# Order of the attention's ramp and steady part, with the first head's maxima ahead of the top-k and preparation in three value banks

## The chip, the cores and the metric

The kernel runs as one program on all 8 cores of one Trainium2 chip, two dies of four cores. Four cores share a sequence of 1024 tokens, each with its own run of tokens; the cores exchange nothing. The metric is the device time in microseconds of the slowest core. Engines are called by the names of the profile: PE (TensorE), ACT (ScalarE), DVE (VectorE), POOL (GpSimd) and SP (SyncE, which issues most transfers).

## What is computed

One block: layer norm, latent attention with three branches, a residual, and then two layers of local attention and feed-forward. The part that the change touches is the attention:

```python
nq = rms(x @ w_cq) ; q = concat(nq @ w_dq_nope, rope(nq @ w_dq_rope))      # 16 heads, 32 + 64
ckv = rms(x @ w_ckv)
a1 = softmax(q @ k1.T, causal) @ v1      # k1, v1 from ckv, k_rope shared by all heads
scores = (x @ w_imp)[..., 0]
idx = sort(top_k(scores, 32))            # 32 tokens of the whole sequence
a2 = softmax(q @ ks.T) @ vs              # ks, vs from x[idx] @ w_selk, x[idx] @ w_selv
a3 = softmax(q @ kw.T, causal) @ vw      # kw, vw from x @ w_wink, x @ w_winv
out = (g0 * a1 + g1 * a2 + g2 * a3) @ w_proj      # g = softmax of (x @ w_gate) over its mean
```

Behind it come two layers of windowed attention (8 heads, window 64) and a gated feed-forward, which the change leaves as they are.

## The kernel before

Each core computes 384 query rows (`NQ`) against 1024 key slots (`T`, eight tiles of 128, `KT`). The program has three parts, each a block that all engines leave together: `prepare`, `latent_attention` and `later_layers`.

`prepare` normalises the tokens on DVE (`statistics`, `normalise`), turns them on PE (`yT`), forms the latents (`z`, `zq`), their roots, the values `V` (`values` on PE, `values_out` on ACT, through banks 0 and 7 by turns), the rounded parts of keys and weights (`yTh`, `wkh` on ACT; `yTl`, `wkl` on POOL) and the keys of branch 1, which all heads share (`kH1`, `kL1`). Every float32 operand of the scores is split into a rounded part (H) and a rest (L), and a product is three matmuls. At its end PE runs eight matmuls whose output nobody reads, `PREP_FILLERS`.

`latent_attention` walks one list, `STEPS`, on every engine; each engine does its share of every step. PSUM's six lower banks are a ring of three pairs; bank 6 gathers a head's output (`OUT`), bank 7 the projection (`ACC`). A step with a third number takes a pair of that number and waits until the pair's last reader is done. The steps of a head `u` are:

- `q`, `k`: project its queries and keys; `qr`, `kr`: rotate them on DVE (four instructions each); `qh`, `kh`: round them on ACT (`qH`, `kHw`); `ql`, `kl`: the rests on POOL (`qL`, `kLw`).
- `mx a j`: scores of branch `a` and query tile `j` for their maxima, read by DVE; six a head. `mt`: turns the six columns of maxima into rows, which ACT copies and SP puts into the queries' extra row by DMA.
- `S i`: scores of key tile `i` for both branches, exponentials on ACT (`pr`), masks and sums on POOL. `W m`: output of two tiles. `den`, `fin`, `wp`: denominators, division, projection.
- `b2s`, `b2m`, `b2t`, `b2p`: the selected branch, four heads at a time, in the slots named by `SELECTED`.

The one-time steps are `ynT`, `imp` (scores of importance), `top`, `cand`, `pick`, `need`, `back`, `kept`, `keep`, `rank`, `sel` (top-k by rounds of eight maxima on DVE, with two small transfers, `cand` and `back`, and the selected tokens by one-hot matmuls), `selv`, `selk`, `selr` (the selected values and keys, and their rotation on DVE), `gate`, `wvo` (eight copies on ACT into `wp`), `wps` (scales `wp` by the gate on DVE) and `selw`. `filler n m` is `m` matmuls into `OUT` whose result nobody reads.

The order is written out by hand: `RAMP` gives the first steps, then `SLOT` is repeated with the head number shifted, and `LATE` puts single steps into given slots. A step such as `(-1, "W 2")` means head `s - 1` in slot `s`.

## Time and profile before

| | |
|---|---|
| median of 3 runs | 491.06 us (490.58 to 492.14) |
| the profiled execution | 490.93 us |
| its span, slowest core (core 2) | 488.9 us |
| spans of the 8 cores | 484.8 to 488.9 us |
| PE busy | 440.7 us (90%) |
| DVE busy | 354.3 us (72%) |
| POOL busy | 299.1 us (61%) |
| ACT busy | 279.0 us (57%) |

The span runs from the first instruction to the last. Times in the rows are microseconds from the span's start. Preparation takes the first 31 us, the attention goes to about 382 us, the rest are the two later layers. The granted clock is given as a share of 2.4 GHz; 0.50 is 1.2 GHz. Where an engine was idle, the profile names what ended the wait.

### The profile page before, as it was taken

The numbers are of one execution on the slowest core, as the hardware profiler recorded it, in microseconds if no ns is written. First come the engines' busy times: TensorE is split into PE (matmuls) and PEld (weight loads), VectorE is DVE, ScalarE is ACT, GpSimd is POOL, SyncE is SP. The second block draws the span as 40 slices with busy tenths as digits, with TensorE's granted clock in tenths as the row PEclk, the third lists the DMA queues.
The fourth block names the chain that finished last, engine by engine and source line by source line (L and its number), as shares of the span: only waits on it lengthen the run. The fifth ranks groups of instructions, "written<-read, shape, count | busy, mean of one in ns | idle before, by whom it ended". The sixth has DMA issues, their size and how long they took to land. (4 is left out here: it accounts for less than half of the span.)

```text
span 488.9 us, 8402 instructions; the slowest of 8 cores (484.8 to 488.9 us)
## 1 busy us (share of the span) xinstructions
PE 440.7 (90%) x2818; PEld 322.6 (66%) x2818; DVE 354.3 (72%) x711; ACT 279.0 (57%) x581; POOL 299.1 (61%) x276
## 2 busy tenths in 40 slices
PE   1798989899999999999999999999988887898896
PEld 1466768666776677676776777776765555774486
DVE  5965975878878867868868778678512369859974
ACT  2665025457466565574673755655544538888954
POOL 1141216787897887987877878889877492004110
PEclk9999957999999999999999999999999989999998
DMA  7930000000000000070000000000000220001100
GB/s 203 188 103 15 0 2 0 2 1 2 2 2 0 2 2 22 1 231 6 1 6 5 2 6 1 7 6 0 7 6 2 54 54 1 1 2 32 23 1 16
DMA packets 14252, 12.46 MB, mean 25 GB/s; under 512 B 4758, under 2 KB 11936, under 8 KB 14148
## 3 DMA queue, kind: packets, MB, share of 16 engines
q1 hardware_dynamic: 13716, 11.45, 9.7%
q10 hardware_dynamic: 496, 0.49, 0.4%
q8 instruction: 23, 0.38, 0.3%
q14 instruction: 17, 0.14, 0.1%
HBM read 10.38 MB, written 0.20 MB: 22 GB/s over the span
## 5 line engine op out<-in xcount | busy, mean ns | idle before, releaser
L854 POOL TENSOR_TENSOR psum<-psum,pr 128x712 f32<-128x712 f32 (+1 forms) x96 | 142.1, 1481 | 12.8 <-ACT pr L781 2.1
L888 DVE TENSOR_REDUCE mneg<-ps 128x1 f32<-128x768 f32 (+2 forms) x96 | 102.9, 1086 | 37.7 <-PE ps L607 37.6
L781 ACT ACTIVATE pr<-ps 128x712 f32<-128x712 f32 (+2 forms) x128 | 88.9, 695 | 64.3 <-PE ps L625 61.1
L835 POOL TENSOR_TENSOR kLw<-kx,kHw 96x1024 fp32r<-96x1024 f32 x16 | 38.6, 2410 | 30.7 <-ACT kHw L767 23.1
L623 PE MATMUL ps<-qL,kH 96*128 96x356 f32 (+1 forms) x128 | 48.7, 381 | 2.1 <-ACT mT L772 1.0
L641 PE MATMUL ps<-pr,V 128*32 128x356 f32 (+2 forms) x256 | 48.1, 440 | 0.0
L641 PE MATMUL ps<-pr,cN 128*32 128x356 f32 (+2 forms) x256 | 48.1, 440 | 0.0
L623 PEld LDWEIGHTS ps<-qL,kH 96*128 96x128 f32 x128 | 24.4, 191 | 31.2 <-issue 26.1
L749 ACT ACTIVATE kx<-ps 32x1024 f32<-32x1024 f32 x16 | 16.3, 1017 | 43.9 <-PE ps L596 43.9
L625 PE MATMUL ps<-qH,kHw 98*128 98x356 f32 (+1 forms) x128 | 41.1, 321 | 0.0
L623 PE MATMUL ps<-qL,kHw 96*128 96x356 f32 (+1 forms) x128 | 40.7, 318 | 0.0
L625 PE MATMUL ps<-qH,kH 98*128 98x356 f32 (+1 forms) x128 | 40.6, 318 | 0.0
L624 PE MATMUL ps<-qH,kLw 96*128 96x356 f32 (+1 forms) x128 | 40.6, 317 | 0.0
L624 PE MATMUL ps<-qH,kL 96*128 96x356 f32 (+1 forms) x128 | 40.5, 316 | 0.0
L845 POOL TENSOR_SCALAR_AFFINE_SELECT pr<-pr 128x256 f32<-128x256 f32 (+1 forms) x48 | 20.1, 419 | 20.4 <-ACT pr L781 20.4
L893 DVE TENSOR_TENSOR tO<-ps,rD 128x356 f32<-128x356 f32 x16 | 8.5, 529 | 31.9 <-ACT rD L787 31.9
L832 POOL TENSOR_TENSOR qL<-qx,qH 96x384 fp32r<-96x384 f32 x16 | 16.0, 1001 | 25.1 <-ACT qH L757 25.1
L869 DVE TENSOR_TENSOR ps<-ps,cs 64x384 f32<-64x384 f32 (+1 forms) x32 | 28.5, 891 | 1.1
L1354 POOL TENSOR_TENSOR f_xb<-f_x,b 128x128 f32<-128x128 f32 x6 | 3.2, 534 | 40.8 <-DVE f_x L1443 28.6
L851 POOL TENSOR_TENSOR psum<-pr 128x712 f32<-128x712 f32 x16 | 27.4, 1716 | 0.3 <-issue 0.3
L607 PE MATMUL ps<-causalr,identr 128*128 128x256 f32 x96 | 27.4, 286 | 0.0
L1350 POOL TENSOR_TENSOR f_turned<-f_turned,f_sines 128x512 f32<-128x512 f32 x12 | 15.1, 1266 | 18.5 <-DVE f_sines L1394 18.5
(291 smaller groups left out, 1144.7 us busy)
## 6 DMA issues: line engine op xcount, KB each, us to landing
wqkv<-in_w_qkv SPq DMA_DIRECT2D x1, 1536.0 KB
f_vO<-f_vN SPq DMA_DIRECT2D x10, 128.0 KB, 2.3
x<-in_x SPq DMA_DIRECT2D x4, 256.0 KB, 7.5
wk<-in_w_wink SPq DMA_DIRECT2D x1, 768.0 KB, 12.2
wselk<-in_w_selk SPq DMA_DIRECT2D x1, 768.0 KB, 6.0
w<-in_w SPq DMA_DIRECT2D x1, 682.0 KB
wq<-in_w_q SPq DMA_DIRECT2D x1, 576.0 KB, 11.8
cs<-in_cos_slots SPq DMA_DIRECT2D x1, 512.0 KB, 12.9
```

The costliest lines, as they stand in the source:

```text
L607: pe.matmul(A[:, 1, w - 2 * P:w], K["identr"][:], K["causalr"][:], start=False, stop=True).then_inc(full[k], 1)
L623: pe.matmul(o, kH[a][kb][0:QK, keys], qL[a][b][:, lo:], start=True, stop=False)
L624: pe.matmul(o, kL[a][kb][:, keys], qH[a][b][0:QK, lo:], start=False, stop=False)
L625: mm = pe.matmul(o, kH[a][kb][:, keys], qH[a][b][:, lo:], start=False, stop=True)
L641: mm = pe.matmul(ps[row:row + 32, OUT, lo:NQ], lhsT, pr[(KT * u + i) % NPR][:, a, lo:], start=(m == 0), stop=(m == KT // 2 - 1))
L781: act.activation(pr[(KT * u + i) % NPR][:, :, lo:], pair(k)[:, :, lo:NQ], ACT.Exp).then_inc(free[k], 1)
L835: pool.tensor_tensor(kLw[u % KEYS_AHEAD][:], kx[0:QK, :], kHw[u % KEYS_AHEAD][0:QK, :].bitcast(F32), ALU.subtract).then_inc(S("kLw_done"), 1)
L845: pool.affine_select(out=d, in_=d, pattern=[[0, 2], [1, at + P - lo]], compare_op=ALU.is_ge, fill=0.0, base=lo - at, channel_multiplier=-1 ...
L851: pool.tensor_tensor(psum[u % 2][:, :, lo:], pr[KT * u % NPR][:, :, lo:], tile[:, :, lo:], ALU.add).then_inc(S("summed"), 1)
L854: pool.tensor_tensor(psum[u % 2][:, :, lo:], psum[u % 2][:, :, lo:], tile[:, :, lo:], ALU.add).then_inc(S("summed"), 1)
L869: dve.tensor_tensor(A[BOTH], A[BOTH], cos, ALU.mult).then_inc(S(name + "_terms"), 1)
L888: dve.tensor_reduce(mneg[:, QT * a + j:QT * a + j + 1], pair(k)[:, :, 0:w], AX.XY, ALU.max, negate=True).then_inc(free[k], 1)
```

## The change

It does these things:

- In preparation: `values` use three banks (0, 7 and 4); five blocks of values stand early, not six; `wqnT` goes through bank 1; ACT rounds `yTh` earlier and so POOL does `yTl` ahead of `wkl`; DVE does the last four `normalise` behind `kL1`; the eight fillers are gone; two loads of `wp` (256 KB each) move from preparation to the beginning of the attention's transfers, and `wps` waits for them.
- `RAMP` is another order: `kr 0` and the maxima of head 0 stand among the rounds of the top-k, `S 0 0` to `S 0 3` ahead of `keep`, and `gate`, `wvo`, `wps` and `selr` stand in it where before `gate`, `wps`, `selw` and `selr` were placed by `LATE`. It holds 68 filler matmuls in 11 groups, before 50 in 6.
- `PAIR_FILLERS` puts 4, 3 and 7 matmuls ahead of `sel`, `selv` and `selk` into the pair that these are about to fill.
- `SLOT` is another order, and `SELECTED` has slot 6 in place of 7.

```diff
--- before.py
+++ after.py
@@ -92,7 +92,8 @@
 def prepare(nc, ins, K, late, ps, S):
     NT = 2 * KT
     CH = 4
-    EARLY = 6
+    EARLY = 5
+    VALUE_BANKS = (0, 7, 4)
     with ExitStack() as ctx:
         def sb(name, shape, dt=F32):
             return ctx.enter_context(nc.sbuf_tensor(name, shape, dt))
@@ -141,7 +142,7 @@
             (K["res"][:], ins["x_own"].rearrange("(t p) c -> p t c", p=P)),
             (late["wproj4"][:], w_proj.rearrange("(g p) c -> p g c", p=P)),
 
-            (wp[32:64, :, :], w_proj.rearrange("(h d) c -> d h c", d=VD)), (wp[96:128, :, :], w_proj.rearrange("(h d) c -> d h c", d=VD)),
+            
             (late["iota"][:], ins["iota"]), (late["cs2"][:], ins["cos_ranks"]),
         ]
         SMALL, WEIGHTS = 16 * len(small), 16 * len(weights)
@@ -236,12 +237,12 @@
                 for r in range(4):
                     rows = slice(32 * r, 32 * r + 32)
                     dve.tensor_copy(dst[rows, :, rows], ps[rows, 6, P * n:P * (n + 1)].rearrange("p (g d) -> p g d", g=QUADS)).then_inc(S("diag"), 1)
-            normalise(3)
 
             for c in range(2):
                 keys = slice(BANK * c, BANK * (c + 1))
                 dve.wait_ge(S("kH1"), c + 1)
                 dve.tensor_tensor(K["kL1"][:, keys], kx1[0:QK, keys], K["kH1"][0:QK, keys].bitcast(F32), ALU.subtract).then_inc(S("kL1"), 1)
+            normalise(3)
 
         @block.gpsimd
         def _(pool):
@@ -255,13 +256,13 @@
             pool.affine_select(out=late["tri"][:], in_=late["tri"][:], pattern=[[1, P]], compare_op=ALU.is_ge, fill=0.0, base=0,
                                channel_multiplier=-1).then_inc(S("tri"), 1)
 
-            pool.wait_ge(S("zk"), 1)
-            pool.wait_ge(S("wkh"), 1)
-            pool.tensor_tensor(K["wkl"][:, 0:H * QK], wk[:], K["wkh"][:, 0:H * QK].bitcast(F32), ALU.subtract).then_inc(S("wkl"), 1)
             for c in range(2):
                 keys = slice(BANK * c, BANK * (c + 1))
                 pool.wait_ge(S("yTh"), c + 1)
                 pool.tensor_tensor(K["yTl"][:, keys], yT[:, keys], K["yTh"][:, keys].bitcast(F32), ALU.subtract).then_inc(S("yTl"), 1)
+            pool.wait_ge(S("zk"), 1)
+            pool.wait_ge(S("wkh"), 1)
+            pool.tensor_tensor(K["wkl"][:, 0:H * QK], wk[:], K["wkh"][:, 0:H * QK].bitcast(F32), ALU.subtract).then_inc(S("wkl"), 1)
             pool.memset(late["wimp"][:], 0.0).then_inc(S("importance_cleared"), 1)
             pool.wait_ge(S("importance_cleared"), 1)
             pool.wait_ge(S("small_loaded"), SMALL)
@@ -291,30 +292,33 @@
 
             def values_out(t):
                 act.wait_ge(S("v_full"), t + 1)
-                act.activation(V[:, t, :], ps[:, 7 * (t % 2), :], ACT.Copy).then_inc(S("v"), 1)
+                act.activation(V[:, t, :], ps[:, VALUE_BANKS[t % 3], :], ACT.Copy).then_inc(S("v"), 1)
 
             for c in range(2):
                 root_of_variance(c)
             for g in range(2):
                 act.wait_ge(S("yT_full"), g + 1)
                 act.activation(yT[:, BANK * g:BANK * (g + 1)], ps[:, g, :], ACT.Copy).then_inc(S("yT"), 1)
-            for c in range(2, 4):
-                root_of_variance(c)
+            root_of_variance(2)
+            for c in range(2):
+                keys = slice(BANK * c, BANK * (c + 1))
+                act.wait_ge(S("yT"), c + 1)
+                act.activation(K["yTh"][:, keys], yT[:, keys], ACT.Copy).then_inc(S("yTh"), 1)
+            root_of_variance(3)
             act.wait_ge(S("lat_copied"), KT // 2)
             act.activation(sqk[:], z[:, :, 0:KVL], ACT.Square).then_inc(S("squares"), 1)
             act.wait_ge(S("latq_copied"), QT)
             act.activation(sqq[:], zq[:], ACT.Square).then_inc(S("squares"), 1)
             act.wait_ge(S("weightsT"), 1)
-            act.activation(wqnT[:].rearrange("p g l -> p (g l)"), ps[:, 7, 0:QUADS * QL], ACT.Copy).then_inc(S("wqnT"), 1)
+            act.activation(wqnT[:].rearrange("p g l -> p (g l)"), ps[:, 1, 0:QUADS * QL], ACT.Copy).then_inc(S("wqnT"), 1)
+            values_out(0)
             act.wait_ge(S("msq"), 2)
             inverse_root(msq[:], ln_msq[:], rrms[:], "rrms", 0)
-            for c in range(2):
-                keys = slice(BANK * c, BANK * (c + 1))
-                act.activation(K["yTh"][:, keys], yT[:, keys], ACT.Copy).then_inc(S("yTh"), 1)
-            values_out(0)
+            values_out(1)
+            values_out(2)
             act.wait_ge(S("key_weights_loaded"), 16)
             act.activation(K["wkh"][:, 0:H * QK], wk[:], ACT.Copy).then_inc(S("wkh"), 1)
-            for t in range(1, EARLY):
+            for t in range(3, EARLY):
                 values_out(t)
             act.wait_ge(S("small_loaded"), SMALL)
             for c in range(2):
@@ -356,20 +360,22 @@
                 for g in range(QUADS):
                     pe.transpose(ps[:, 6, P * n + KVL * g:P * n + KVL * (g + 1)], w[:, P * g:P * (g + 1)], ident[0:KVL, 0:KVL])
             for g in range(QUADS):
-                mm = pe.transpose(ps[:, 7, QL * g:QL * (g + 1)], wqn[:, P * g:P * (g + 1)], ident[0:QL, 0:QL])
+                mm = pe.transpose(ps[:, 1, QL * g:QL * (g + 1)], wqn[:, P * g:P * (g + 1)], ident[0:QL, 0:QL])
             mm.then_inc(S("weightsT"), 1)
 
             def values(t):
                 if t == 0:
                     pe.wait_ge(S("value_weights_loaded"), 16)
-                    pe.wait_ge(S("wqnT"), 1)
-                if t >= 2:
-                    pe.wait_ge(S("v"), t - 1)
-                pe.matmul(ps[:, 7 * (t % 2), :], yT[:, P * t:P * (t + 1)], wwinv[:], start=True, stop=True).then_inc(S("v_full"), 1)
+                if t == 2:
+                    pe.wait_ge(S("latq_copied"), QT)
+                if t >= 3:
+                    pe.wait_ge(S("v"), t - 2)
+                pe.matmul(ps[:, VALUE_BANKS[t % 3], :], yT[:, P * t:P * (t + 1)], wwinv[:], start=True, stop=True).then_inc(S("v_full"), 1)
 
             for t in range(EARLY):
                 values(t)
 
+            pe.wait_ge(S("wqnT"), 1)
             pe.wait_ge(S("zk"), 1)
             pe.wait_ge(S("latq_copied"), QT)
             for t in range(KT):
@@ -388,9 +394,6 @@
             mm.then_inc(S("abs_full"), 1)
             for t in range(EARLY, KT):
                 values(t)
-            pe.wait_ge(S("yTh"), 2)
-            for _ in range(PREP_FILLERS):
-                pe.matmul(ps[:, 4, :], K["yTh"][:, 0:P], K["yTh"][:, 0:BANK], start=True, stop=True)
 
 
 
@@ -401,37 +404,40 @@
 NQX = 8
 AHEAD = 3
 KEYS_AHEAD = 2
-SELECTED = [3, 7, 9, 15]
+SELECTED = [3, 6, 9, 15]
 AFTER = 6
-PREP_FILLERS = 8
 
 
 
 
 
 SLOT = [
-    (-1, "S 6", 0), (-1, "S 7", 2), (1, "kl"), (-1, "b2m", 1), (-1, "W 2"), (0, "S 0", 0), (0, "S 1", 2), (1, "kh"), (1, "mx 0 0", 0), (2, "q", 1),
...
+    (-1, "S 6", 0), (-1, "W 1"), (-1, "S 7", 2), (-3, "b2p"), (0, "S 0", 0), (1, "kl"), (-1, "b2m", 1), (0, "S 1", 2), (1, "mx 0 0", 0), (1, "kh"),
...
 ]
 
 
 
 
 RAMP = [
-    ("qr 0",), ("q 0", 1), ("ynT 0", 2), ("filler 0 6",), ("imp 0", 1), ("top 0 0",), ("top 0 1",), ("top 0 2",), ("ql 0",), ("wvo 0", 0), ("filler 1 16",), ("k 0", 0), ("top 0 3",),
...
+    ("qr 0",), ("q 0", 0), ("ynT 0", 2), ("kr 0",), ("k 0", 1), ("ql 0",), ("kl 0",), ("filler 0 10",), ("mx 0 0 1", 2), ("filler 1 7",), ("imp 0", 1), ("qh 0",), ("top 0 0",),
...
 ]
 
 LATE = [
-    (3, 1, "wps 0"), (1, 27, "gate 0", 0), (2, 24, "selw 0", 1), (1, 1, "selr 0"),
+    (1, 7, "selw 0", 1),
 ]
+
+
+PAIR_FILLERS = {("sel", 0): 4, ("selv", 0): 3, ("selk", 0): 7}
 
 
 def named(text):
@@ -548,6 +554,8 @@
             sp.dma_start(kx[QK:, :], ins["key_rows"]).then_inc(S("key_rows"), 16)
             sp.dma_start(late["wselv"][:], ins["w_selv"]).then_inc(S("selected_value_weights"), 16)
             sp.dma_start(late["wselk"][:], ins["w_selk"]).then_inc(S("selected_key_weights"), 16)
+            for rows in (slice(32, 64), slice(96, 128)):
+                sp.dma_start(wp[rows, :, :], ins["w_proj"].rearrange("(h d) c -> d h c", d=VD)).then_inc(S("output_weights"), 16)
             before.clear(sp)
             each = -(-len(later) // (H - AFTER))
             for step in STEPS:
@@ -581,6 +589,8 @@
                     k, n = PLACE[step]
                     wait_past(pe, free[k], n)
                     A = pair(k)
+                for _ in range(PAIR_FILLERS.get(step, 0)):
+                    pe.matmul(A[:, 0, :], K["wkh"][:, 0:P], K["yTh"][:, 0:BANK], start=True, stop=True)
                 if op == "filler":
 
                     for _ in range(step[2]):
@@ -917,6 +927,7 @@
 
                     wait_read(dve, "wvo", 0)
                     dve.wait_ge(S("scales"), 4)
+                    dve.wait_ge(S("output_weights"), 32)
                     dve.tensor_scalar(wp[:], wp[:], late["scale"][:, 0:1], None, ALU.mult).then_inc(S("output_scaled"), 1)
                 elif op == "top":
```

The order on DVE from the search for the threshold (`left`) to `kept` and the first rotation of keys (`kt`, `kx`). Before:

```order
L949 SCALAR_TENSOR_TENSOR left<-left,sel_s 1x256
L958 MATCH_REPLACE sel_d<-needles,score 8x128
L958 MATCH_REPLACE sel_d<-needles,sel_d 8x128 x3
L961 TENSOR_TENSOR kept<-sel_d,score 8x128
L888 TENSOR_REDUCE mneg<-ps 128x1
L964 COPY keptT<-ps 128x8
L866 TENSOR_TENSOR kt<-ps,cs 32x1024
```

After, at the same place:

```order
L960 SCALAR_TENSOR_TENSOR left<-left,sel_s 1x256
L911 TENSOR_SCALAR gl<-ps 128x3
L913 TENSOR_REDUCE gm<-gl 128x1
L915 TENSOR_SCALAR ge<-gl,gm 128x3
L917 TENSOR_REDUCE gs<-gx 128x1
L919 RECIPROCAL gr<-gs 128x1
L921 TENSOR_SCALAR gate<-gx,gr 128x3
L925 TENSOR_TENSOR scale<-gate,cols 32x1 x4
L876 TENSOR_TENSOR kt<-ps,cs 32x1024
L877 TENSOR_TENSOR kt<-ps,cs 32x1024
L879 TENSOR_TENSOR ps<-ps,cs 64x1024
L882 TENSOR_TENSOR kx<-ps,kt 64x1024
```

The gate and `kr 1` moved between the threshold and `kept`; the rotation of head 0's keys, which came behind `kept`, moved ahead of the top-k.

The order on DVE at the third head's keys (`kx`) and the rotation of the selected keys (`K`, with `ka` and `kt`). Before:

```order
L866 TENSOR_TENSOR kt<-ps,cs 32x1024
L867 TENSOR_TENSOR kt<-ps,cs 32x1024
L869 TENSOR_TENSOR ps<-ps,cs 64x1024
L872 TENSOR_TENSOR kx<-ps,kt 64x1024
L993 TENSOR_TENSOR ka<-K,cs 64x512
L994 TENSOR_TENSOR kt<-K,cs 32x512
L995 TENSOR_TENSOR kt<-K,cs 32x512
L997 TENSOR_TENSOR K<-ka,kt 64x512
```

After:

```order
L931 TENSOR_SCALAR wp<-wp,scale 128x2048
L1004 TENSOR_TENSOR ka<-K,cs 64x512
L1005 TENSOR_TENSOR kt<-K,cs 32x512
L1006 TENSOR_TENSOR kt<-K,cs 32x512
L1008 TENSOR_TENSOR K<-ka,kt 64x512
L876 TENSOR_TENSOR kt<-ps,cs 32x1024
L877 TENSOR_TENSOR kt<-ps,cs 32x1024
L879 TENSOR_TENSOR ps<-ps,cs 64x1024
L882 TENSOR_TENSOR kx<-ps,kt 64x1024
```

`wps` and `selr` moved ahead of the rotation of the third head's keys.

The order on PE at the end of a slot that has a quarter of the selected branch: `k` (its last matmul), `b2s` (`qx,K`), `mt` (`ident,mneg`), `S 5`. Before:

```order
L596 MATMUL ps<-yTh,wkh 128x512
L716 MATMUL ps<-qx,K 32x384 x4
L612 MATMUL ps<-ident,mneg 6x128
L623 MATMUL ps<-qL,kH 128x356
L624 MATMUL ps<-qH,kL 128x356
```

After:

```order
L606 MATMUL ps<-yTh,wkh 128x512
L726 MATMUL ps<-qx,K 32x384 x4
L651 MATMUL ps<-pr,cN 32x356
L651 MATMUL ps<-pr,V 32x356
L651 MATMUL ps<-pr,cN 32x356
L651 MATMUL ps<-pr,V 32x356
L622 MATMUL ps<-ident,mneg 6x128
L633 MATMUL ps<-qL,kH 128x356
```

`W 0` of the slot's own head moved between `b2s` and `mt`, which take the same pair of banks.

## Rows read from the trace of the kernel before

**Rows 1.** Cores: span and mean granted clock, the slowest and the fastest.
```profile
core 0: 484.8 us, clock 0.982
...
core 2: 488.9 us, clock 0.975
```

**Rows 2.** Core 2 by stretch: length, busy PE, PEld, DVE, ACT, POOL, granted clock, DMA.
```profile
69.00:101.80 32.80, 29.49 (x172) 23.84 (x172) 25.49 (x28) 16.43 (x26) 21.67 (x17) 0.85 0.00 1
...
193.50:211.83 18.33, 18.18 (x122) 13.17 (x121) 13.88 (x16) 10.87 (x19) 15.94 (x13) 1.00 0.13 43
...
250.86:271.62 20.76, 20.12 (x139) 14.33 (x138) 16.73 (x21) 11.87 (x21) 15.92 (x13) 1.00 0.02 5
```

**Rows 3.** The same view of core 2, PE alone: busy, granted clock, DMA share, GB/s.
```profile
62.00:64.00 2.00, 2.00 (x5) 0.50 0.00 0
...
400.00:402.00 2.00, 2.00 (x6) 0.50 0.92 208
```

**Rows 4.** Timeline of core 2: `selk` on PE, `kh` of heads 2 and 3.
```profile
68.58 5.22 PE L703 MATMUL ps<-selT,wselk 128*96 128x32 f32 x32
94.09 1.06 ACT L767 ACTIVATE kHw<-kx 98x1024 fp32r<-98x1024 f32 x1 [3.22 <-DVE kx L872]
116.48 1.06 ACT L767 ACTIVATE kHw<-kx 98x1024 fp32r<-98x1024 f32 x1
```

**Rows 5.** Timeline of core 0: `selk` on PE, `kh` of head 3.
```profile
65.04 2.83 PE L703 MATMUL ps<-selT,wselk 128*96 128x32 f32 x32
111.81 1.06 ACT L767 ACTIVATE kHw<-kx 98x1024 fp32r<-98x1024 f32 x1
```

**Rows 6.** Timeline of core 2, end of preparation: start, length, engine, instruction.
```profile
24.28 4.25 DVE L180 TENSOR_SCALAR yn<-x,mv,rstd 128x128 f32<-128x128 f32 x4
28.84 2.41 PE L393 MATMUL ps<-yTh 128*128 128x512 f32 x8
29.59 1.07 ACT L294 ACTIVATE V<-ps 128x512 f32<-128x512 f32 x2
31.55 0.88 PE L576 MATMUL ps<-res,ident 128*128 128x384 f32 x2 [0.30 <-PEq L96]
```

**Rows 7.** Timeline of core 2, PE in the later layers.
```profile
399.11 0.68 PE L1182 MATMUL ps<-ident,f_turned 128*128 128x128 f32 x4 [2.28 <-POOL f_turned L1350]
```

**Rows 8.** Groups by line: busy, mean ns of one, idle before.
```profile
L888 DVE TENSOR_REDUCE mneg<-ps 128x1 f32<-128x768 f32 (+2 forms) x96 | 102.9, 1086 | 37.7 <-PE ps L607 37.6
...
L866 DVE TENSOR_TENSOR kt<-ps,cs 32x1024 f32<-32x1024 f32 x16 | 19.4, 1216 | 3.9 <-PE ps L596 2.6
```

**Rows 9.** Timeline of core 2 in the ramp.
```profile
37.38 1.16 PE L674 MATMUL ps<-wproj,wdv_diag 128*128 128x128 f32 x8
38.29 3.92 PE L587 MATMUL ps<-yTh,wkh 128*128 128x512 f32 x16
38.57 4.89 ACT L801 ACTIVATE wp<-ps 32x512 f32<-32x512 f32 x8 [3.18 <-PE ps L674]
42.02 0.42 DVE L941 MAX8 top<-sel_s 1x8 f32<-1x256 f32 x1 [1.86 <-DMA sel_s<-best]
64.61 0.37 PE L612 MATMUL ps<-ident,mneg 128*6 128x128 f32 x1
73.83 0.59 ACT L805 ACTIVATE K<-ps 96x512 f32<-96x512 f32 x1 [4.00 <-PE ps L703]
74.61 0.54 PE L623 MATMUL ps<-qL,kH 96*128 96x356 f32 x1
```

**Rows 10.** Timeline of core 2: last instruction of `selr`, first and last of `gate` on DVE.
```profile
96.47 1.11 DVE L997 TENSOR_TENSOR K<-ka,kt 64x512 f32<-64x512 f32 x1
108.94 0.16 DVE L901 TENSOR_SCALAR gl<-ps 128x3 f32<-128x3 f32 x1 [0.48 <-PE ps L670]
110.75 0.70 DVE L915 TENSOR_TENSOR scale<-gate,cols 32x1 f32<-32x1 f32 x4
```

**Rows 11.** Waits of core 2, whole span: in total, times, longest.
```profile
PEld ps L612 <- ACT sel_s L814: 3.9, 3, 1.5
```

19 rows, old and new, of tables (RAMP, SLOT) are left out of this document.

## The prediction

> **What bounds the kernel now.** I read the spans of the cores first [rows 1]: core 2 ends last at 488.9 us, core 0 ends 4.1 us sooner with the same program. The timed execution was 490.93 us, so 2.0 us lie outside the span. It stands 0.13 us under the median of the runs, 491.06, and I make the sum against 490.93.
>
> Then the stretches. In the steady part one head takes 18.33 us, of which TensorE is busy 18.18 and GpSimd 15.94 [rows 2]. TensorE sets that rate, and reordering can only remove its waits. A slot with a quarter of the selected branch takes 20.76 us. The ramp (31.5 to 101.8 us) is different: TensorE is busy there too, but much of it is filler and work at half speed. In 69.0 to 101.8 us its granted clock averages 0.85, and in 62 to 64 us it is 0.50, the 1.2 GHz level [rows 2, 3]. That is where the cores part. On core 2 the 32 `selk` matmuls ran inside the slow spell and took 5.22 us; on core 0 they took 2.83 us, and the keys of head 3 (`kHw`) start to be rounded at 111.81 us on core 0 against 116.48 on core 2 [rows 4, 5]. So the slowest core carries a penalty of 4.7 us at that point, and the time is the slowest core's.
>
> **Preparation.** Before, eight fillers on TensorE close it (28.84 to 31.25), and the attention's first matmul starts at 31.55. ScalarE's last two copies end at 30.66, and VectorE's last four `normalise` took 4.25 us beside GpSimd's subtractions, ahead of `kL` [rows 6]. After: no fillers, two 256 KB loads of `wp` fewer on SyncE's queue, value blocks in three banks, so that TensorE and ScalarE wait less for one another, and `normalise(3)` last. Laying ScalarE's same instructions one behind another in the new order I get its end at about 29.1 us instead of 30.66, and VectorE's at 29.5 to 29.8. I take an attention start of 30.0, a gain of **1.5 us**; ends: 0 (VectorE blocked as before at the end) and 2.5 (ScalarE's end sets it). Against this edit speaks the row of the 4.25 us itself: four small instructions stretched over GpSimd's subtractions, and the change moves `yTl` to about 14.3 to 16.9 us, beside `normalise(2)`. I charge 1.1 us to VectorE's chain for that and have it in the 30.0. The Trainium skill, SBUF — State Buffer, section Who interferes with whom, says that a VectorE instruction in a two-port mode and a GpSimd instruction exclude each other for a whole instruction. The trace agrees: 4.25 us for four such instructions beside GpSimd's. By that rule the sum would be the one I have.
>
> The same edit takes the eight fillers away that stood ahead of the attention. By my order TensorE has nothing from about 27.4 to 30.0 us. The trace shows what a like gap did: after an idle of 2.28 us before 399.11 the granted clock was 0.50 in 400 to 402 us [rows 3, 7]. Whether a gap does it differs from core to core, as the selection shows [rows 4, 5], but one core in eight is enough. Cost: if the first 3.5 us of matmuls, up to `k 0`, run at half speed, half of that is lost, which is **+1.7 us** on the path (ends 0 and +3.5). The Trainium skill, TensorE: Matmul & The Clock Gate, section What's actually happening, says that the idle default is the throttled clock and that activity lifts it. By that rule alone the sum would be what I took; nothing of it enters the numbers.
>
> **The ramp.** I placed the new order instruction by instruction with durations of rows: `kr` is four times 1.22 us, a maximum about 1.09 us [rows 8], sixteen fillers 3.92 us, thus 0.245 each, `wvo`'s eight copies 4.89 us on ScalarE, a small transfer 1.86 us of waiting [rows 9]. Times from the attention's first matmul, at full clock, in brackets what core 2 had before: top-k starts at 11.2, since `kr 0` and one maximum stand ahead of it, its candidates are read from 19.1 on (10.5), `mt 0` is at 20.5 (33.1) and `S 0 0` at 26.3 (43.1) [rows 9]. So head 0's scores start nearly 17 us sooner. But little of that lasts. VectorE goes on with the gate (2.5 us, 108.94 to 111.45 [rows 10]), `kr 1` (4.9) and only then `kept`, which ends at 35.3. Keep, rank, four maxima and the one-hot follow; `sel` ends near 47.2, `selk` near 55.6 (42.2, [rows 4]). Then `K`'s copy 0.6 [rows 9], `selr` 3.5 (from the end of `kx` at 94.1 to 97.58 [rows 4, 10]) and `kr 2` 4.9 stand in a row, so head 2's keys are rounded from 64.6 on (62.5, [rows 4]). Ahead of that `kl 2` and `ql 2` hold back GpSimd's last sums of head 0: GpSimd, ready at 50, waits to 61. From there the new ramp is lighter: `selr`, the gate and `wps` (VectorE) are done, and head 3's rounding comes 19.2 us later where it took 22.4 [rows 4]. That gives 83.8 us from the attention's start instead of 84.9, **-1.1 us**. I put its error at 2.5 us either way. The fillers are hidden: of 68 in the ramp nearly all stand where a bank pair is still being read; what they would cost uncovered is 0.245 us each.
>
> The 17 us therefore turn into one: the third head's keys are next late, behind selection, `selr` and `kr 2` on VectorE.
>
> **After the ramp.** `selw` (a matmul group like `wvo`'s, 1.16 us [rows 9]) leaves slot 2 and is placed where TensorE waits anyway: **-1.1 us**. The later load of `wp` costs nothing: it is wanted 50 us later. In the steady slot TensorE has the same matmuls and the same number of changes between single-pass and multi-pass groups (six), so 18.3 us stay. Only the turn of the maxima differs: in three slots it waited in all 3.9 us for ScalarE's copy of `b2s` [rows 11], and now `W 0` stands between them (about 1 us each, thus -3); against it `b2t` now stands right ahead of `mx 0 2` on the same pair, about +0.7 each, thus +2. Net **-1.0 us**, ends -3.5 and +3.5 (0.3 us on each of twelve slots). In the tail `den` now stands ahead of `W 3`, but GpSimd's sums set that: 0.
>
> **Sum**: -1.5 + 1.7 - 1.1 - 1.1 - 1.0 = -3.0 us, so 490.93 - 3.0 = **487.9 us**. This supposes that the clock holds through the selection: seven groups of small matmuls now have 14 fillers and maxima among them.
>
> **Rivals.** (1) The clock falls in the selection all the same, on at least one core. Place: between `rank` and `selk`. There some 14 us of TensorE's work, the 14 fillers with it, is the path; part of it overlaps ScalarE's `wvo`. Priced like core 2 against core 0 [rows 4, 5] it costs 4.7 us, so **492.6 us**, slower than before; it decides as soon as `selk` runs at 5.2 instead of 2.8 us on one core. For it: before, the spell began at 61 us behind just such small matmuls although 19 fillers stood a little earlier. Against: the new fillers stand directly at them. (2) The steady order loses 0.3 us a slot, because a pair is asked for before its reader is done (`b2t`, or `S 0` before the row of maxima has landed, where I find only 0.5 us of room). Twelve slots, +3.6: **491.5 us**, no change. (3) The change does not do what it says: head 0's maxima come earlier, but `kr 2` ends 2.5 us later than I placed it, and all is even at head 3: **490.4 us**. (4) The start stays at full clock (1.7) and the steady order removes the small wait in every slot as well (2.2 more): **484.0 us**.
>
> **How the numbers follow.** My forecast has 0.50 with its own range 484.8 to 489.6 at nine in ten; (1) 0.18; (2) 0.11; (3) 0.09; (4) 0.12. A measurement of this kernel tells about 0.3%, 1.5 us, from no change. Faster: 0.47 of the forecast, all of (4), a little of (3): 0.61. Within: 0.21. Slower: 0.18. The range runs from under (4) to over (1)'s centre: 483.3 to 493.0.
>
> **What would show it.** Right: the attention starts at 30 us; `S 0 0` near 56 to 58 us; `selk` under 3 us on all cores; head 2's keys rounded near 94 to 97 us, so no earlier than before; a wait of about 12 us on GpSimd ahead of `ql 2`; the steady slot at 18.3; spans of the cores closer together. Wrong: a granted clock of 0.50 between 70 and 90 us (rival 1); steady slots over 18.5 us (rival 2); `kr 2` ending before 90 us, which would mean that VectorE's row of work is shorter than I laid it.

## The result and the profile after

| | before | after |
|---|---|---|
| median | 491.06 us | 486.25 us (485.88 to 486.58) |
| ratio to before, 95% interval | | 0.9877 (0.9838 to 0.9916) |
| the profiled execution | 490.93 us | 486.58 us |
| its span, slowest core | 488.9 us (core 2) | 484.6 us (core 7) |
| spans of the 8 cores | 484.8 to 488.9 us | 478.9 to 484.6 us |
| PE, DVE, POOL, ACT busy | 440.7, 354.3, 299.1, 279.0 us | 441.3, 349.8, 296.7, 277.6 us |

The kernel became 1.2% faster by the ratio, 4.8 us by the medians: 486.25 us, where 487.9 was forecast. It had 4 runs. Executions in which one die ran slowly as a whole, its cores at a mean granted clock down to 0.81, are left out of all medians and ratios here. The cores of the changed kernel (the view answers to [rows 1]):

```profile
core 0: 480.2 us, clock 0.996
core 1: 484.1 us, clock 0.986
...
core 6: 478.9 us, clock 0.999
core 7: 484.6 us, clock 0.986
```

The clock is higher than before on all of them, but the cores do not end closer together: 5.7 us lie between core 6 and core 7. I read core 7, the slowest, against core 2 of before, and core 6 where the clock matters.

**Preparation.** Timeline of core 7, start and length in us, answering to [rows 6]:

```profile
15.26 1.88 DVE L181 TENSOR_SCALAR yn<-x,mv,rstd 128x128 f32<-128x128 f32 x4
...
26.64 1.55 ACT L295 ACTIVATE V<-ps 128x512 f32<-128x512 f32 x3
...
27.03 1.40 DVE L181 TENSOR_SCALAR yn<-x,mv,rstd 128x128 f32<-128x128 f32 x4
...
28.75 0.88 PE L584 MATMUL ps<-res,ident 128*128 128x384 f32 x2 [1.26 <-PEq L97]
```

The last four `normalise` take 1.40 us instead of 4.25, since POOL is not beside them with its long subtraction. ACT ends at 28.2, DVE at 28.4, and the attention starts at 28.75. `normalise(2)`, whose first instruction now runs beside `yTl`, takes 1.88 us, 0.8 more than in the kernel before (core 2):

```profile
15.27 1.11 DVE L180 TENSOR_SCALAR yn<-x,mv,rstd 128x128 f32<-128x128 f32 x4
```

**Clock.** The windows of core 7 (length, busy PE, PEld, DVE, ACT, POOL, granted clock, DMA share, GB/s), which answer to [rows 2, 3]:

```profile
28.00:30.00 2.00, 1.25 (x4) 0.82 (x5) 0.43 (x2) 0.19 (x1) 0.00 (x0) 1.00 0.05 14
30.00:32.00 2.00, 2.00 (x14) 1.70 (x13) 1.61 (x3) 1.63 (x5) 0.00 (x0) 1.00 0.98 252
...
68.00:70.00 2.00, 2.00 (x9) 2.00 (x8) 0.66 (x1) 0.77 (x1) 2.00 (x2) 0.50 0.00 0
...
90.00:92.00 2.00, 0.98 (x5) 1.01 (x6) 1.93 (x3) 0.00 (x0) 1.39 (x2) 0.92 0.00 1
92.00:94.00 2.00, 1.77 (x7) 1.31 (x7) 0.77 (x1) 1.20 (x2) 0.06 (x1) 0.50 0.00 0
...
306.08:324.20 18.12, 18.12 (x123) 13.09 (x122) 13.86 (x16) 10.85 (x19) 15.95 (x13) 1.00 0.02 4
...
116.50:342.34 225.84, 223.38 (x1512) 161.77 (x1511) 173.18 (x195) 134.05 (x225) 191.19 (x156) 1.00 0.06 17
```

The start of the attention keeps 2.4 GHz. In the attention there are three short spells at 0.50 (1.2 GHz), at 68 to 71, at 92 to 98 and at 375 to 378 us; core 6 has none of them. (Below they are called by their ranges over all cores.) The steady slot takes 18.12 us instead of 18.33. From head 3's keys to head 15's (starts of `kLw` on POOL) it takes 225.84 us, before 229.37 on core 2.

**Selection and the keys of heads 2 and 3.** Core 7 first, then core 6:

```profile
81.45 2.82 PE L713 MATMUL ps<-selT,wselk 128*96 128x32 f32 x32
...
89.44 0.99 POOL L842 TENSOR_TENSOR qL<-qx,qH 96x384 fp32r<-96x384 f32 x1 [11.51 <-ACT qH L767]
...
91.02 0.40 PE L633 MATMUL ps<-qL,kH 96*128 96x356 f32 x1 [2.39 <-issue]
...
92.80 1.06 ACT L777 ACTIVATE kHw<-kx 98x1024 fp32r<-98x1024 f32 x1 [3.03 <-DVE kx L882]
...
115.31 1.05 ACT L777 ACTIVATE kHw<-kx 98x1024 fp32r<-98x1024 f32 x1
```

```profile
91.45 1.06 ACT L777 ACTIVATE kHw<-kx 98x1024 fp32r<-98x1024 f32 x1 [3.03 <-DVE kx L882]
...
111.47 1.05 ACT L777 ACTIVATE kHw<-kx 98x1024 fp32r<-98x1024 f32 x1
```

`selk` takes 2.82 or 2.83 us on all eight cores. From the attention's start head 2's keys come after 64.05 us on core 7 and 62.5 on core 6; head 3's come 22.5 us later on core 7 and 20.0 on core 6. So the slow core has lost 1.5 us in the spell at 68 to 71 us, ahead of head 2's keys, and 2.5 us in the one behind the idle of 2.39 us ahead of `S 1 0`.

So the 4.35 us between the two profiled executions divide as follows, core 2 before against core 7 after: start of the attention -2.80 (31.55 to 28.75); from there to head 3's `kHw` +1.63 (84.93 to 86.56); from there to its `kLw` +0.05; to head 15's -3.53; the rest +0.35 (141.91 to 142.26). In sum -4.30, and -4.35 with what lies outside the span.

### The profile page after: what moved, and what is told of

The parts are those of the page before. It is cut to its first block and busy times, and to the rows that moved or that the text cites. A ratio compares the mean times of both kernels' runs of the same rounds, so it can differ in the third digit from the quotient of the medians.

```text
span 484.6 us, 8462 instructions; the slowest of 8 cores (478.9 to 484.6 us)
## 1 busy us (share of the span) xinstructions
PE 441.3 (91%) x2842; PEld 321.7 (66%) x2842; DVE 349.8 (72%) x711; ACT 277.6 (57%) x581; POOL 296.7 (61%) x276
## 5 line engine op out<-in xcount | busy, mean ns | idle before, releaser
L898 DVE TENSOR_REDUCE mneg<-ps 128x1 f32<-128x896 f32 (+2 forms) x96 | 101.8, 1086 | 57.3 <-PE ps L617 57.0
L855 POOL TENSOR_SCALAR_AFFINE_SELECT pr<-pr 128x256 f32<-128x256 f32 (+1 forms) x48 | 18.6, 389 | 17.0 <-ACT pr L791 17.0
L617 PE MATMUL ps<-causalr,identr 128*128 128x256 f32 x96 | 27.4, 286 | 0.0
L634 PEld LDWEIGHTS ps<-qH,kL 96*128 96x128 f32 x128 | 24.6, 193 | 0.4 <-issue 0.3
L634 PEld LDWEIGHTS ps<-qH,kLw 96*128 96x128 f32 x128 | 24.7, 193 | 0.0
```

Source lines behind the costliest of these rows:

```text
L617: pe.matmul(A[:, 1, w - 2 * P:w], K["identr"][:], K["causalr"][:], start=False, stop=True).then_inc(full[k], 1)
L634: pe.matmul(o, kL[a][kb][:, keys], qH[a][b][0:QK, lo:], start=False, stop=False)
L898: dve.tensor_reduce(mneg[:, QT * a + j:QT * a + j + 1], pair(k)[:, :, 0:w], AX.XY, ALU.max, negate=True).then_inc(free[k], 1)
```

## The experiments

Every kernel of the experiments was timed in five rounds beside the kernel before; the changed kernel has its 4 runs of the first measurement alone. The experiments ran in three groups on three chips, and the kernel before took 492.39 us beside prep_alone, old_steady, no_pair_fillers and gap_fillers, 491.95 beside before_no_fillers, old_ramp, hold_clock and hold_clock_rank, and 492.44 beside the last four, where it had taken 491.06 beside the changed kernel. So kernels of different groups, and the changed kernel with any of them, are better compared by their ratios than by their medians. A spell hits some of the cores, so I give means over the cores of one profiled execution beside the time; the last column is the mean span over the cores of all runs. The stretches: **start**, the attention's first matmul; **ramp**, from there to head 3's `kLw`; **steady**, to head 15's `kLw`; **rest**, to the end.

| kernel | ratio to before (95%) | median us | start | ramp | steady | rest | mean span | mean span, all runs |
|---|---|---|---|---|---|---|---|---|
| before | | 491.06 | 30.96 | 84.45 | 229.36 | 141.76 | 486.52 | 487.46, 487.49, 487.65 by group |
| before_no_fillers | 0.9993 (0.9979 to 1.0008) | 491.64 | 30.32 | 85.82 | 229.36 | 141.64 | 487.14 | 487.14 |
| prep_alone | 0.9959 (0.9940 to 0.9978) | 490.65 | 28.57 | 86.05 | 229.38 | 141.49 | 485.49 | 485.61 |
| old_steady | 0.9958 (0.9937 to 0.9980) | 490.04 | 28.41 | 87.50 | 228.38 | 141.63 | 485.91 | 485.87 |
| old_ramp | 0.9971 (0.9947 to 0.9995) | 490.13 | 28.68 | 86.20 | 228.04 | 142.05 | 484.96 | 484.74 |
| old_ramp_fillers | 0.9923 (0.9896 to 0.9950) | 487.70 | 28.41 | 84.61 | 228.12 | 141.67 | 482.81 | 482.58 |
| selw_back | 0.9913 (0.9897 to 0.9930) | 488.21 | 28.69 | 85.50 | 227.84 | 142.06 | 484.09 | 484.41 |
| no_pair_fillers | 0.9896 (0.9870 to 0.9923) | 487.75 | 28.28 | 86.98 | 225.91 | 141.87 | 483.04 | 482.45 |
| **after** | 0.9877 (0.9838 to 0.9916) | 486.25 | 28.93 | 86.20 | 225.89 | 141.13 | 482.16 | 481.68 |
| gap_fillers | 0.9871 (0.9846 to 0.9896) | 486.54 | 28.38 | 85.04 | 225.91 | 142.48 | 481.81 | 481.76 |
| hold_clock | 0.9863 (0.9843 to 0.9883) | 485.33 | 28.32 | 84.35 | 225.94 | 141.95 | 480.56 | 480.57 |
| hold_clock_rank | 0.9858 (0.9841 to 0.9876) | 485.05 | 28.23 | 84.87 | 225.94 | 141.66 | 480.71 | 481.29 |
| hold_tail | 0.9823 (0.9804 to 0.9841) | 483.52 | 28.64 | 83.95 | 225.94 | 140.94 | 479.48 | 479.76 |
| hold_tail_start | 0.9826 (0.9808 to 0.9845) | 483.64 | 28.53 | 84.14 | 225.93 | 141.13 | 479.74 | 479.94 |

The steady stretch is the same within 0.3 us on all cores of a kernel; the ramp and the rest differ from core to core, by up to 6 us in old_ramp_fillers, as the spells at 0.50 fall. The one profile of the kernel before is a favourable one: its mean span is 486.52 us, where the means over many runs are 487.5 to 487.7.

### The preparation alone

```diff
 (the changed kernel, with)
-SELECTED = [3, 6, 9, 15]      # and the new RAMP, SLOT, LATE
+SELECTED = [3, 7, 9, 15]      # and the old ones
-PAIR_FILLERS = {("sel", 0): 4, ("selv", 0): 3, ("selk", 0): 7}
+PAIR_FILLERS = {}
```

> Only the change in preparation, with the old RAMP, SLOT, SELECTED and LATE. Theory (the gains add, preparation gives about 2.8 us and the start of the attention keeps its clock): attention's first matmul near 28.7 us instead of 31.55, time near 488.2 us. Rival (what preparation gives is waited away in the old ramp, or the first matmuls run at 0.50): 490 to 491.5 us, with the keys of head 3 rounded at the same time as before (about 116 us).

The attention starts 2.4 us sooner in the mean, and the time falls by 2.0 us (0.9959), the mean span over all runs by 1.9. So most of what preparation gives arrives. The median, 490.65 us, lies in the rival's range, but beside a kernel before that took 492.39; neither case was right. In the one profile the same old ramp takes 86.05 us instead of 84.45: `selk` ran at 5.2 us on six cores, in the profile of before on four. That is as much as the profiles of one kernel can differ by their spells, and whether the old ramp takes part of the gain back is not shown.

### Its fillers alone

```diff
-PREP_FILLERS = 8
+PREP_FILLERS = 0
```

> The kernel before with PREP_FILLERS = 0 and nothing else. If ScalarE's last copies set the end of preparation (30.66 us on core 2), the attention starts 0.2 to 0.5 us sooner and the time stays within 0.5 us of before or rises where the clock falls in the first matmuls. If the eight fillers were what the attention waited for, it starts up to 2.4 us sooner, as in the changed kernel (28.8 us). The prediction's step (half speed at the start without them): granted clock 0.50 in the first 3.5 us of the attention, 1.7 us more.

0.9993, the same. The attention starts 0.6 us sooner in the mean: all but that of the eight fillers' 2.4 us was hidden behind ACT, whose last copies end at 31.3 us here on core 2, 0.3 us ahead of the attention. So what preparation gives is mostly its new order (0.6 of 2.4 us is the fillers that went). And with TensorE idle for 1.55 us ahead of the attention the clock did not fall, core 2 of this kernel:

```profile
30.00:32.00 2.00, 0.45 (x3) 0.32 (x3) 0.79 (x1) 1.27 (x3) 0.94 (x2) 1.00 0.00 0
32.00:34.00 2.00, 2.00 (x13) 1.55 (x12) 0.82 (x2) 0.83 (x2) 0.00 (x0) 1.00 0.34 20
```

### The old steady part, and `selw` back in slot 2

```diff
 (old_steady: the changed kernel, with the old SLOT and)
-SELECTED = [3, 6, 9, 15]
+SELECTED = [3, 7, 9, 15]
-    (1, 7, "selw 0", 1),
+    (1, 6, "selw 0", 1),

 (selw_back: the changed kernel, with)
-    (1, 7, "selw 0", 1),
+    (2, 22, "selw 0", 1),
```

> The changed kernel with the old SLOT and SELECTED; selw stays at the early place in slot 1. Theory (the new order of the steady part gives 0.2 us in each plain slot and the waits for b2s go): 1.5 to 2.5 us slower than the changed kernel, 487.8 to 488.8 us, plain slots 18.3 us again. Rival (the slots gained only by selw going): within 0.5 us of 486.25 us.

> The changed kernel with selw in slot 2 again, all else as it is. From the slots of old_ramp (20.49 against 17.56 and 19.21 against 19.96 us) I expect the way from head 3's keys to head 15's to be 228.0 instead of 225.9 us and the time 2.1 us over the changed kernel. The prediction's own term was 1.1 us. Slot 1 may give some of it back (1.2 us of TensorE fewer there): not under +0.9.

old_steady costs more than I expected: 490.04 us, 3.8 over the changed kernel (4.0 by the ratios). Of its mean span's 3.75 us, 2.5 are in the steady stretch and 1.3 in the ramp, whose last slot is already of `SLOT`. It has spells in 90 to 98 us on all eight cores. selw_back gives 227.84 instead of 225.9 us, as expected, so in the new order `selw` is worth 1.9 us, not 1.1. All of it is in slot 2: there `kLw` of head 3 to head 4 takes 19.50 us (core 4), in the changed kernel 17.56 (core 7), and nothing is given back:

```profile
112.56 2.38 POOL L845 TENSOR_TENSOR kLw<-kx,kHw 96x1024 fp32r<-96x1024 f32 x1 [0.27 <-ACT kHw L777]
...
132.06 2.39 POOL L845 TENSOR_TENSOR kLw<-kx,kHw 96x1024 fp32r<-96x1024 f32 x1 [0.29 <-ACT kHw L777]
```

```profile
116.50 2.38 POOL L845 TENSOR_TENSOR kLw<-kx,kHw 96x1024 fp32r<-96x1024 f32 x1 [0.28 <-ACT kHw L777]
...
134.06 2.38 POOL L845 TENSOR_TENSOR kLw<-kx,kHw 96x1024 fp32r<-96x1024 f32 x1 [0.28 <-ACT kHw L777]
```

The windows of these two stretches (selw_back first) and the one wait of TensorE in the first show why it is more than the group's own 1.16 us. TensorE has 1.16 us more of work, and it then waits 0.78 us for ScalarE's copy of the group's result (`vw`):

```profile
112.56:132.06 19.50, 18.72 (x127) 13.40 (x126) 13.77 (x16) 11.52 (x20) 15.90 (x13) 1.00 0.00 1
```

```profile
116.50:134.06 17.56, 17.56 (x119) 12.43 (x118) 13.78 (x16) 10.86 (x19) 15.95 (x13) 1.00 0.00 1
```

```profile
120.00 0.43 PE L633 MATMUL ps<-qL,kH 96*128 96x356 f32 x1 [0.78 <-ACT vw L819]
```

In the old order the same step out of slot 2 is worth 1.0 us (229.38 in prep_alone, 228.38 in old_steady), which is what the prediction's term said. So the two changes of the steady part do not add: the new order gives 1.5 us with `selw` in slot 2 and 2.5 us without it. (The old ramp with its late steps differs there by 0.2 us, 228.04 in old_ramp against 227.84.) In slot 1, where `selw` went, it costs nothing that is seen: a core without a spell comes to head 3's `kHw` 82.5 us after its start in both selw_back and the changed kernel.

### The old ramp, without and with the fillers in the selection

```diff
 (old_ramp: the changed kernel, with the old RAMP and)
-    (1, 7, "selw 0", 1),
+    (3, 1, "wps 0"), (1, 31, "gate 0", 0), (2, 22, "selw 0", 1), (1, 1, "selr 0"),
-PAIR_FILLERS = {("sel", 0): 4, ("selv", 0): 3, ("selk", 0): 7}
+PAIR_FILLERS = {}
 (old_ramp_fillers: the same with)
+PAIR_FILLERS = {("sel", 0): 4, ("selv", 0): 3, ("selk", 0): 7}
```

> The changed kernel with the old RAMP (and its LATE steps, selw in slot 2 again, no fillers ahead of sel, selv and selk): preparation and the steady part new. Theory (the new ramp itself gives nothing on the slowest core, because the clock falls in it; only selw going out of slot 2 gives 1.2 us): 1 to 2 us slower than the changed kernel, 487.3 to 488.3 us. Rival (the new ramp gives the 1.1 us that the prediction named, and selw its 1.1): 488.5 to 489 us. A third case, that the new ramp costs time on the slowest core: 485 us or less.

> old_ramp with the 4, 3 and 7 fillers ahead of sel, selv and selk that the changed kernel has. It asks whether the new ramp's order or its fillers in the selection give what the changed kernel has over old_ramp. Rival (the fillers do): selk 2.8 us on all cores, from the attention's start to head 3's keys about 83 to 85 us, mean of the cores, instead of 86.2, and 485.5 to 488 us. Theory (the order does, through the fillers' cover by maxima and scores): the 14 fillers lie wholly on the path in the old order (3.4 us), so it gains nothing over old_ramp: 489 to 491 us.

old_ramp loses 4 us against the changed kernel, more than either theory said (490.13 us). The 14 fillers alone give 2.4 of it back (487.70 us). The expectation that they gain nothing in the old order fell: `selk` takes 2.83 to 3.30 us on all cores, where it took 5.2 on seven of eight, and the mean ramp falls from 86.20 to 84.61 us, though two cores of that profile ran their ramp at 0.81 (last section). On core 6 of old_ramp_fillers no spell was seen in the ramp, and it came to head 3's `kHw` 81.2 us after its start (27.89):

```profile
65.48 2.83 PE L712 MATMUL ps<-selT,wselk 128*96 128x32 f32 x32
```

```profile
109.09 1.06 ACT L776 ACTIVATE kHw<-kx 98x1024 fp32r<-98x1024 f32 x1 [0.58 <-DVE kx L881]
```

The new order needs 82.5 us for the same on a core without a spell. So the order of the ramp, taken alone, is 1.3 us longer at full clock. It also holds `wps`, which the old order has in slot 3. selw_back is the same comparison over whole runs: it was timed in the same group, and against old_ramp_fillers it has only `RAMP` and the places of `gate`, `wps` and `selr` new. Its mean span is 484.4 us against 482.6, its median 488.21 against 487.70 (the intervals of the ratios overlap). So with the fillers the new ramp's order shows no gain. Without them (no_pair_fillers against old_ramp) the median is 2.4 us shorter, but 2.1 of that are in the steady stretch, and the mean ramp is 0.8 us longer. What the new ramp has over the old with the same fillers is `selw` out of slot 2 (1.9 us of the steady stretch). Old ramp, fillers and an early `selw` together were not tried.

### The changed kernel without the fillers in the selection

```diff
-PAIR_FILLERS = {("sel", 0): 4, ("selv", 0): 3, ("selk", 0): 7}
+PAIR_FILLERS = {}
```

> The changed kernel without the 14 fillers ahead of sel, selv and selk. If they hold the clock, the granted clock falls to 0.50 between 72 and 84 us, selk takes 5.2 instead of 2.8 us and the time rises by 2 to 4 us (488 to 490). If they are only uncovered work (14 times 0.245 us on a TensorE that has no idle there), selk ends up to 3.4 us sooner, still at 2.8 us, and the time falls by up to 3 us (483 to 486). The prediction's own step (they are hidden) would give no change without them as long as the clock holds.

They hold the clock. Without them `selk` takes 5.17 to 5.22 us on all eight cores. Core 1:

```profile
77.86 5.22 PE L713 MATMUL ps<-selT,wselk 128*96 128x32 f32 x32
```

```profile
74.00:76.00 2.00, 1.73 (x11) 1.38 (x11) 0.81 (x3) 1.93 (x4) 1.92 (x2) 0.90 0.00 0
76.00:78.00 2.00, 1.58 (x4) 0.92 (x4) 1.56 (x3) 0.90 (x2) 1.77 (x2) 0.50 0.00 0
```

But they are on the path too: here `selk` starts 49.1 us after the attention (77.86 - 28.75), on core 6 of the changed kernel 51.2 (80.10 - 28.94), and both end it at about 54. The net gain of the fillers in the new order is therefore small, 0.8 us in the mean ramp and 0.9 us by the ratios (the intervals of the two overlap), less than the 2 to 4 expected.

### Fillers in the idle stretches

```diff
 (gap_fillers: the changed kernel, with)
+    ("S", 0, 3): 3, ("S", 1, 0): 8          (added to PAIR_FILLERS)
 (hold_clock: the changed kernel, with)
+    ("S", 1, 0): 8                          (added to PAIR_FILLERS)
-("filler 7 11",)  ... ("filler 9 9",)
+("filler 7 13",)  ... ("filler 9 12",)
 (hold_clock_rank: hold_clock, with)
+    ("rank", 0): 4
 (hold_tail: hold_clock, with)
+    ("b2t", 3): 9
 (hold_tail_start: hold_tail, with, at PE's end of preparation)
+            pe.wait_ge(S("yTh"), 2)
+            pe.wait_ge(S("diag"), 8)
+            for _ in range(3):
+                pe.matmul(ps[:, 6, :], K["yTh"][:, 0:P], K["yTh"][:, 0:BANK], start=True, stop=True)
```

> The changed kernel with 3 more fillers ahead of S 0 3 (an idle of 0.85 us) and 8 ahead of S 1 0 (an idle of 2.4 us), in the pair that each is about to fill. Theory (the idle ahead of S 1 0 is what brings the clock to 0.50 in 92 to 98 us on the slowest cores, and costs them 2.5 us between the keys of head 2 and of head 3): no 0.50 in 90 to 99 us on any core, head 3's keys 20.0 us behind head 2's on all, time 483.5 to 485 us. Rival (the clock falls there for a cause that fillers do not touch, or head 3 is late for another reason): 486 to 487 us.

> The changed kernel with 8 fillers ahead of S 1 0 and with the groups ahead of S 0 0 and S 0 3 raised from 11 to 13 and from 9 to 12, so that they fill TensorE's idle of 0.5 and 0.85 us and lie on no path (with the 3 ahead of S 0 3 in the pair itself, 0.7 us went onto the path). Theory: the clock holds in 90 to 99 us on all cores (20.1 us from head 2's to head 3's keys), and if the idle ahead of S 0 3 is what brings 0.50 in 67 to 71 us, head 1's to head 2's keys take 28.3 us on all cores too: 482.5 to 484 us. Rival (the spell at 67 to 71 us has another cause, the small matmuls of rank): 29.8 us remain on some cores, 484.5 to 486 us.

> hold_clock with 4 more fillers right ahead of rank, which lie on the path (4 times 0.245, 1.0 us). If rank's small matmuls bring the clock down in 67 to 71 us, head 1's to head 2's keys take 29.3 us on all cores and the slowest core gains 0.5 us over hold_clock at most; if they do not matter there, every core loses 1.0 us against hold_clock.

> hold_clock with 9 fillers ahead of the last b2t, in its idle of 2.4 us before the attention's end, in the pair that it is about to fill. Theory (that idle brings 0.50 for some 3 us on several cores): no 0.50 in 366 to 378 us on any core, 0.5 to 1.5 us off the mean of the cores' last part; time 483.5 to 485 us. Rival (the last part varies through the idle in the later layers alone): as hold_clock, 485.3 us.

> hold_tail with 3 fillers at the end of preparation, in the idle of 1.3 us (2.4 on a core now and then) ahead of the attention. If the start of the attention falls to 0.50 only where that idle was 2.4 us (one core in eight in two of the profiles, 1.6 us each), it never does so now, and the slowest core gains up to 0.5 us on average: 483 to 484.8 us. If the fillers reach past ScalarE's last copy, every core loses up to 0.5 us.

**The spell at 90 to 98 us** is settled as to its cause. In the changed kernel seven of eight cores had it, and in none of the 40 core profiles of these five kernels does it appear; from head 2's to head 3's keys all 40 take 20.0 us. Its worth in time is less clear: gap_fillers took 486.54 us, where I had expected 483.5 to 485, and hold_clock 485.33, in its rival's range; their ratios' intervals overlap that of the changed kernel, and the mean span over all runs is the same in gap_fillers and 1.1 us shorter in hold_clock. The fillers fill what had been idle: it was the wait for the row of maxima that SP puts in by DMA. Core 7 of hold_tail:

```profile
86.76 2.12 PE L593 MATMUL ps<-yTh,wkh 128*128 128x512 f32 x8
89.17 0.43 PE L633 MATMUL ps<-qL,kH 96*128 96x356 f32 x1 [0.29 <-DMA qH<-mT]
```

**The fillers ahead of `S 0 3`** in gap_fillers missed: the pair is asked for first and the idle of 0.85 us is the wait for the pair, so they stood behind the idle and cost 0.7 us. In hold_clock they write to bank 6 and cost nothing.

**The spell at 67 to 71 us** is not settled. It begins with no idle just ahead of it, 1 to 2 us behind the small matmuls of `rank` (core 7 of the changed kernel):

```profile
64.88 1.70 PE L691 MATMUL ps<-keptT,one 128*128 128x7 f32 x14
```

It was on four cores of the changed kernel, on two in gap_fillers and hold_clock, on one in hold_clock_rank, on none in hold_tail and on two in hold_tail_start. Neither the idle ahead of `S 0 3` nor `rank` is shown to be its cause. The fillers ahead of `rank` put head 2's keys 0.9 us later on every core, and the time is the same as hold_clock's.

**The spell at 368 to 380 us** is settled too. It follows the wait for the last selected group's weights, first on core 7 of the changed kernel, then filled on core 7 of hold_tail:

```profile
373.53 0.52 PE L736 MATMUL ps<-ident,sel_d 128*128 128x128 f32 x3 [2.43 <-DVE sel_d L1029]
```

```profile
366.81 2.33 PE L593 MATMUL ps<-yTh,wkh 128*128 128x512 f32 x9
369.25 0.55 PE L736 MATMUL ps<-ident,sel_d 128*128 128x128 f32 x3
```

Seven cores of hold_clock were at 0.50 there, all eight of gap_fillers, three of the changed kernel, and no core of hold_tail or hold_tail_start. Against hold_clock the rest is 1.0 us shorter in the mean, and the time 1.8 us (483.52; 2.0 by the ratios, whose intervals do not meet). That it is more than the mean may be because the slowest core is the one on which the losses meet; this is not shown.

**The start of the attention** keeps its clock where TensorE was idle for 1.25 us ahead of it, and the clock fell on one core each of gap_fillers, hold_clock, hold_tail and selw_back, where that idle was 2.35, 2.41, 2.03 and 3.06 us. Then the first keys came 1.6 us later, and in three of the four it was the slowest core. But core 4 of old_ramp, with the same preparation, was idle for 2.60 us and kept its clock, as did three cores that were idle for 1.6 to 1.9 us. So a long idle there makes the fall likely and not certain. Core 2 of gap_fillers:

```profile
28.00:30.00 2.00, 1.00 (x3) 0.75 (x4) 0.67 (x3) 0.42 (x1) 0.07 (x1) 0.92 0.01 4
30.00:32.00 2.00, 2.00 (x7) 1.29 (x7) 0.71 (x2) 0.71 (x2) 0.00 (x0) 0.50 0.76 171
```

With three fillers at the end of preparation the idle is 0.55 to 0.58 us on all cores and none fell, but the median is the same as hold_tail's (483.64 against 483.52). At 4 cores in 88 without them, it is too rare for four runs to tell.

**hold_tail** beats both kernels: 0.9823 (0.9804 to 0.9841), where the changed kernel has 0.9877 (0.9838 to 0.9916); all its runs, 482.84 to 484.63 us, are under all of the changed kernel's, though on another chip. Seven of its cores hold 2.4 GHz in all windows read (26 to 110 and 358 to 420 us), and their spans are 478.7 to 480.6 us:

```profile
core 0: 481.3 us, clock 0.993
core 1: 478.9 us, clock 1.000
...
core 7: 478.7 us, clock 1.000
```

## Why the prediction was right, and where it was not

The time was 1.65 us under the forecast and in its range. The number came out; the step on the ramp, the largest part of the change, did not. The sum was -3.0 and the profile shows -4.35; its terms, in the order of the text:

| term | forecast | measured |
|---|---|---|
| preparation | -1.5 | -2.8 on the slowest cores, -2.0 in the mean |
| clock at the start | +1.7 | 0 |
| ramp to head 3's keys | -1.1 | +1.6 (core 2 against core 7), +1.8 in the mean |
| `selw` | -1.1 | -1.9 (in the old order -1.0) |
| order of the steady part | -1.0 | -1.6 (without `selw` in slot 2: -2.5) |
| tail | 0 | +0.4 on the slowest core, -0.6 in the mean |

- **Preparation** was mis-sized. I had ACT end at 29.1 and DVE at 29.5 to 29.8; they ended at 28.2 and 28.4. The charge of 1.1 us for `yTl` beside `normalise(2)` was 0.8. The new order on ScalarE and VectorE gives most of the term; the eight fillers were 0.6 us of it.
- **Clock at the start** failed. The step took an idle of 2.6 us (27.4 to 30.0); it was 1.26. The price was right: where the clock did fall, it cost 1.6 us, on four of the five cores whose idle was over 2 us. As that is 4 cores of 88 with this preparation, it is a chance and not a term.
- **The ramp** failed in its sign. The order itself was laid out well. On core 6, at full clock, `S 0 0` came 25.1 us after the start (26.3 forecast), `selk` ended at 54.0 (55.6) and `kHw` of head 2 came at 62.5 (64.6); GpSimd was ready at 49.1 and waited 10 us ahead of `ql 2` (50 to 61), and `selk` was 2.8 us everywhere. But I set 83.8 us, laid out without a spell, against core 2's 84.9, which held one. Measured were 82.5 without and 86.6 with, and the old order with the same fillers needs 81.2 without. (The +1.8 in the mean is against the favourable profile of before.) The 4 us of spells are still there, 1.5 at 67 to 71 and 2.5 at 91 to 98, only elsewhere. What I asked was whether the clock falls between `rank` and `selk`; there it did fall, on four cores and for 3.4 us, and I did not ask it of the idle ahead of `S 1 0`.
- **`selw`** was mis-sized for the new order: the term took its duration, 1.16 us, and its removal gave 1.9, as it also took a wait of 0.78 us with it. For the old order, from which it was worked out, the term is right.
- **The steady order** had the right sign. The plain slot fell by 0.2 us although I kept it at 18.3: TensorE's small idle ahead of its `mt` is gone. From head 3's keys to head 15's TensorE itself is idle for 2.5 us, before for 4.0. Its waits for `b2s` ahead of `mt` fell from 2.3 to 0.7 us, its waits for `b2t` ahead of the maxima rose from 0.2 to 1.7. So -3 and +2 had the right signs and were both too large; the weight loads (PEld), from which the 3.9 us of [rows 11] are, still wait 2.7.
- **The rivals.** (1), the clock falling in the selection, came in a small part. By its deciding sign, `selk` at 5.2 us, it did not come: the 14 fillers hold the clock there, and without them `selk` was at 5.2 us on all cores. But the clock was at 0.50 from 68 to 71 us on four cores, just behind `rank`, which is the place that it named and touches its sign (0.50 between 70 and 90 us); that cost 1.5 us. Its price of 4.7 us was read too high: core 0 started 1.1 us sooner than core 2 (30.46 against 31.55), so the longer spell itself cost 3.6. (2) and (3) did not come; (3) also does not add up, as 2.5 us later at head 3 would be 86.3 us and not even with 84.9. (4) came in kind: the start at full clock, and a steady part that gave 1.4 us more than forecast, not 2.2. What kept the time from its 484.0 us is the ramp, +1.6 instead of -1.1.

```profile
30.46 0.88 PE L576 MATMUL ps<-res,ident 128*128 128x384 f32 x2 [0.30 <-PEq L96]
```

- **The signs.** The attention started before 30 us, head 2's keys were rounded at 92.8 us on core 7 and not at 94 to 97, and the cores' spans did not come closer together. `selk` and GpSimd's wait came as forecast.

The errors of the terms (-1.3, -1.7, +2.7, -0.8, -0.6, +0.4) cancel in large part, and that they do is luck.

## What to carry to other kernels

Compare a new order with the old one at the same clock, core by core: a spell at half clock is 1.5 to 3.6 us here, more than most reorderings move, and when one is filled away others are left elsewhere. Where a spell follows an idle, fill the idle ahead of it with matmuls into a bank that is free already, ahead of the wait that makes the idle (here a small DMA and another engine's chain of work); behind that wait they are plain cost. An operation taken out of a slot that is bound by TensorE can be worth more than its own duration, as it takes the wait for its result with it (1.9 us in the new order, 1.0 in the old): two reorderings need not add.
